# A four-layer graph network: where 60 scatters of output rows stand among the gathers

**Profile.** The page is one execution under the profiler, slowest core; times in us unless marked ns, Lnnn a source line. Parts: engine busy times, 40 slices in busy tenths (PEclk is TensorE's granted clock), DMA queues, the critical chain, the costliest instruction groups (busy, mean ns, idle before and its releaser), DMA issues.

```text
span 3427.7 us, 21197 instructions
## 1 busy us (share of the span) xinstructions
PE 974.9 (28%) x4012; PEld 635.3 (19%) x4012; DVE 1958.7 (57%) x4084; ACT 318.2 (9%) x580; POOL 2409.6 (70%) x2248
## 2 busy tenths in 40 slices
PE   8936223134450222200000006653330032123300
PEld 2215222122230111000000005542330032111100
DVE  9958555783347557856122528886884243277710
ACT  4002100011110111000000002221110000000000
POOL 7777770477745774676566677777778777777776
PEclk9965555555655655555555555556775555555655
DMA  7252110110001010300011202221003100000000
GB/s 260 80 198 62 37 22 10 36 35 18 17 20 45 23 23 23 124 14 18 24 19 19 83 23 67 73 67 54 12 11 56 38 12 12 12 11 11 11 10 10
DMA packets 161771, 145.90 MB, mean 43 GB/s; under 512 B 104857, under 2 KB 145891, under 8 KB 160214
## 3 DMA queue, kind: packets, MB, share of 16 engines
q1 hardware_dynamic: 90134, 111.72, 9.7%
q0 software_dynamic: 71488, 32.78, 5.6%
HBM read 56.56 MB, written 88.71 MB: 42 GB/s over the span
## 4 chain that ended last, share of the span: by engine, by line
POOL 53%; issue 22%; DVE 12%; PE 5%; DMA 4%; DVEq 3%; ACT 1%; POOLq 1%; SPq 0%
POOL arena L981 24%; POOL arena L1025 7%; POOL out_dram L1112 6%; POOL t_pair L1116 6%; POOL out_dram L1135 6%; POOL t_source_last L1060 2%; POOL live_rows L998 2%; PE products L806 1%; DVE arena L1359 1%; DMA arena<-in_x_dram 1%; POOL second_rows L1053 1%; DVE arena L1358 1%; DVEq L1147 1%; PE turned L798 1%; DVEq L1150 1%
## 5 line engine op out<-in xcount | busy, mean ns | idle before, releaser
L981 POOL DMA_INDIRECT arena<-t_x,dst_rows_early x392 | 448.1, 1143 | 179.8 <-issue 119.1
L1112 POOL DMA_INDIRECT out_dram<-arena,out_dst_i x196 | 218.1, 1113 | 68.1 <-issue 61.5
L1116 POOL DMA_INDIRECT t_pair<-arena,place_i x196 | 210.2, 1072 | 72.6 <-issue 62.2
L798 PE MATMUL turned<-identity,staged 128*128 128x128 f32 (+1 forms) x302 | 77.1, 428 | 607.1 <-DVEq L1150 606.3
L1135 POOL DMA_INDIRECT out_dram<-arena,index_i x196 | 200.0, 1021 | 64.0 <-issue 62.1
L981 POOL DMA_INDIRECT arena<-node_rows,src_i x196 | 199.9, 1020 | 61.6 <-issue 59.4
L981 POOL DMA_INDIRECT arena<-t_x,src_i x196 | 199.0, 1015 | 59.7 <-issue 59.7
L981 POOL DMA_INDIRECT arena<-t_gcn,dst_rows_early x196 | 196.2, 1001 | 61.8 <-issue 61.8
L981 POOL DMA_INDIRECT dst_rows_early<-in_x_dram,place_i x196 | 196.8, 1004 | 60.4 <-issue 59.4
L998 POOL DMA_INDIRECT live_rows<-dst_rows_early,index_i x64 | 82.0, 1281 | 134.0 <-issue 134.0
L1238 DVE TENSOR_REDUCE mean<-arena 128x28 f32 (+1 forms) x49 | 53.1, 1084 | 215.3 <-POOLq L984 139.6
(11 more groups left out here) (557 smaller groups left out, 3568.9 us busy)
## 6 DMA issues: line engine op xcount, KB each, us to landing
node_rows<-arena SPq DMA_DIRECT2D x2, 7056.0 KB, 28.8
arena<-in_x_dram SPq DMA_DIRECT2D x28, 448.0 KB, 3.4
out_dram<-arena SPq DMA_DIRECT2D x28, 448.0 KB, 2.5
t_x<-arena SPq DMA_DIRECT2D x4, 3136.0 KB, 17.1
t_own<-arena SPq DMA_DIRECT2D x2, 3528.0 KB, 11.5
staged<-in_x_dram SPq DMA_DIRECT2D x14, 448.0 KB
t_second<-arena SPq DMA_DIRECT2D x2, 3136.0 KB
t_x<-staged SPq DMA_DIRECT2D x14, 448.0 KB, 2.5
```

The lines of the kernel that those rows point to most:

```text
L798: i = nc.tensor.transpose(psT[0:gw, g * P:g * P + n], hc[0:n, g * gw:(g + 1) * gw], ident[0:n, 0:n])
L981: pool.indirect_dma_start(cols(t), None, table, offs(t, i)).then_inc(chunk_sem[c], 16)
L1112: pool.indirect_dma_start(out, offs(t, idx_outd), B[:, t, :], None, bounds_check=N - 1, oob_is_err=False).then_inc(scat, 16)
L1116: pool.indirect_dma_start(t_pair, offs(t, idx_pos), XD[:, t, :], None, bounds_check=SLOTS - 1, oob_is_err=False).then_inc(S["pair_scattere ...
```

**Timings so far.**

| what | value |
|---|---|
| time, median of 3 runs | 3419.71 us (3417.62 to 3427.17) |
| time of the profiled execution | 3429.47 us |
| its span | 3427.7 us |
| GpSimd (POOL) busy | 2409.6 us, 70% |
| VectorE (DVE) busy | 1958.7 us, 57% |
| TensorE (PE) busy | 974.9 us, 28% |
| share of the chain that ended last | POOL 53%, issue 22%, DVE 12% |
| L981, gather of `t_x1` and `t_x2` rows, x392 | 448.1 us, 1143 ns each |
| L1112, `scatter_out`, x196 | 218.1 us, 1113 ns each |
| L1135, output rows of attention, x196 | 200.0 us, 1021 ns each |

**Task.**

```python
edge_index = jnp.stack([src, dst])
h = jnp.maximum(_layernorm(x, axis=-1), 0.0)
x = x + _L0_gnn_ref(h, edge_index, L0_gnn_W1, L0_gnn_b1, L0_gnn_W2, L0_gnn_b2)   # two GCN convolutions
h = jnp.maximum(_layernorm(x, axis=-1), 0.0)
x = x + _L1_gnn_ref(h, src, dst)                                                 # ten propagation steps
h = jnp.maximum(_layernorm(x, axis=-1), 0.0)
x = x + _L2_gnn_ref(h, edge_attr_2, L2_gnn_weight, edge_index)                   # spline convolution
h = jnp.maximum(_layernorm(x, axis=-1), 0.0)
x = x + _L3_gnn_ref(h, edge_index, L3_gnn_w, L3_gnn_fc_w, L3_gnn_fc_b, L3_gnn_bias)  # attention, 4 heads
return x
```

**Modification.** The first call of `scatter_out` takes 74 columns in place of 14, and the second, between the two gathers, takes none. VectorE's wait for 74 columns and everything else stay as they are.

```diff
-OUT_SPLIT = (14, 74)
+OUT_SPLIT = (74, 74)
```

**Predicted.** GpSimd, issuing one indirect transfer after another, was taken to bound the kernel. 77.3 + 34 + 4.5 = 116 us in place of 98.1, about 18 us more, gave 3437 us, range 3428 to 3443.

**After the run.** About level: a run takes 0.49% more time than it did.

| | before | after |
|---|---|---|
| median | 3421.84 us (6 runs, 3417.62 to 3427.17) | 3439.14 us (6 runs, 3434.54 to 3442.51) |
| ratio | 1 | 1.0049, 95% interval 1.0036 to 1.0062 |
| span of the profiled execution | 3427.7 us | 3437.7 us |
| GpSimd busy | 2409.6 us | 2386.9 us |
| VectorE waits for the scatters of 74 columns | 60.2 us | none |

A forecast was written before the change was run, and what follows sets the result against it.

The forecast's parts named there:

- The 77.3 us in front of the second-layer gather: GpSimd before the second-layer gather: 60 moved scatters at 1.29 us each cost 77.3 us, nothing taken off beside the spline stage.
- The gap: GpSimd between second- and third-layer gathers: nothing to do from 2628.2 until the table is stored at about 2662.5, 34 us.
- The stall behind it: First third-layer gather: VectorE's last pass, 2660.51 to 2667.20, should hold it for another 4.5 us.
- What it replaced: Between the gathers before: 98.1 us, 77.3 for scatters and 20.8 for landing and stalls; 116 us after, about 18 more.
- The freed wait of VectorE: VectorE's attention-source stage no longer waits for scatters; no gain counted, as GpSimd never waits for that stage.
- The other side: Scatters suffer much less from VectorE's spline work than gathers, and the store ends sooner: 3418 us; chance of faster 0.03.

**Why the prediction was right.**

**The main cause.** The scatters had filled the time in which GpSimd, the engine that sets the end, must wait for the store of the third-layer table. Taken out of there, they leave GpSimd idle for 33.3 us and then stalled for 5.7 us on one VectorE pass, 39.0 us where the kernel before had lost 20.8 us besides the scatters themselves. The difference, 18.2 us, stands behind the 17.3 us that the kernel became slower. With 20 of the 60 columns put back between the gathers, the kernel took 3421.73 us, as before the change; with 9 put back, 3426.97; with none, 3439.14.

**The 77.3 us in front of the second-layer gather.** The prediction had the 60 scatters cost as much in front of the gather as between the gathers, at 1.29 us each, with nothing taken off for the neighbourhood of the spline stage. The traces agree: the stretch up to the end of the second-layer gather, less 1.29 us for each scatter in it, is 284.7 us after the change, and 288.7 and 283.6 us with the scatters at their old place (the kernel before, and the same with half of the third-layer table stored earlier). The 5 us between these two are more than any effect of the place that these traces show; an effect below 5 us stays open.

**The gap.** Predicted at 34 us, from the last gather's end to the table in memory; the change was followed by a wait of 33.3 us for that store. Two small errors nearly cancel in this: the table lay in memory 32.3 us after the gather's end, because the store ended some 1.8 us sooner without the scatters, and GpSimd started 1 us later than that, which the prediction had not counted (estimates from the DMA engines' busy share). The prediction took the end of the store from the DMA engines' busy share, not from the store's row in the timeline, whose 23.4 us would have given a gap of 26 us, and that would have been 7 us too short. When the changed kernel stored one half of the table already before the spline stage, the wait fell to 11.7 us and the time to 3426.07 us, so it is the store that GpSimd waited for.

**The stall behind it.** The prediction had the first third-layer gather held by VectorE's last long pass for 4.5 us; measured were 5.7 (6.67 us for a gather of 0.94), as it started earlier within the pass. The Trainium skill, GPSIMD Engine Reference, section Specifications, says that GpSimd's SBUF interfaces are shared with VectorE and contended by VectorE instructions in a 2-port performance mode or with two inputs in SBUF, the on-chip memory. The trace agrees for this pass: VectorE's addition at L1224 reads two tiles of SBUF and takes 6.69 us, and the gather issued within it ended 0.8 us after it. It does not for the scans at L1216, which read two tiles as well: beside them a gather took 0.1 us longer, in the changed kernel with half of the table stored earlier.

**What it replaced.** The prediction set 98.1 us of before (77.3 for the scatters, 20.8 for landing and three stalls) against 116 us. Two of the three stalled scatters took 6.49 and 6.83 us; the prediction points at a third without its row, which is this one of the kernel before:

```profile
2653.80 7.13 POOL L1112 DMA_INDIRECT out_dram<-arena,out_dst_i  x1 [0.31 <-issue]
```

Measured after the change: from the end of the last second-layer gather at 2698.84 to the second third-layer gather at 2739.10, less one interval of 1.25 us between gathers, and with the 77.3 us: 39.0 + 77.3 = 116.3 us. The difference of 18 us stands beside 17.3 measured (the interval of the ratio gives 12 to 21) and 16.8 from the stretch behind the gather in the traces.

**The freed wait of VectorE.** VectorE waited 60.2 us for the 74 columns before the change and not at all after it. The prediction gave this no worth, as GpSimd never waits for that stage. That holds: with 20 of the 60 columns put back this wait was 8.7 us in place of 60.2, and the time was that of before, 3421.73 us.

**The other side.** Faster would have needed scatters that suffer less beside the spline stage than gathers, and a shorter store. The first does not show, by the 284.7 us above. The second is there but small: the store ended about 29.6 us after its issue, where it had taken about 31.4 us before, 1.8 us against a loss of 17.3.

**What to carry to other kernels.**

Work that can stand anywhere in the program of the limiting engine is worth most where that engine would otherwise wait; before moving it, look for the wait that it covers, which no row of the profile shows as long as it is covered. It need not be more than fills the hole: here 20 of 60 columns did it, and 9 left a wait of 14.9 us. Read the length of such a hole from when the transfer has landed (the DMA engines' busy share falling), not from the transfer's row on its queue.

**What the runs showed of the hardware.**

- The two stores of the table move 3136 KB each, and they are not alike. The half from `XS`, whose rows of 32 floats lie 36 floats apart, ran at 144 to 150 GB/s and took about 25 us to land; the half from a dense tile ran at 401 GB/s, and GpSimd waited 11.7 us for it, landing of the last gather included. Of the first, 18582 packets carried 2.38 MB in 17 us, 128 bytes each; the second went in 128 pieces of 25 KB. The Trainium skill, DMA: Bandwidth & Descriptors, section Specifications, gives 512 bytes as the smallest transfer that reaches line rate. The trace agrees: the pieces of 128 bytes ran at less than half the rate of the dense half. So with the half from `XS` stored earlier GpSimd waited 11.7 us and not the 18 us that two equal halves would have left.
- A GpSimd transfer issued beside VectorE's 32 scans takes 1.04 to 1.08 us in place of 0.94 us for a gather, while one issued 0.4 to 2.5 us into a pass of 6.69 us over two tiles waits for all that is left of the pass (5.10 to 7.13 us). One issued 0.01 us after the start of such a pass was not held (0.94 us). Short instructions can do it too: in the kernel before, 32 instructions at L2265 of some 0.57 us each followed one another for 15.88 us; the gather issued 2.2 us into them took 14.50 us and ended 0.8 us behind the last, while the one ahead of it took 1.29 us. Why these hold a gather and the 32 scans of 0.54 us each do not stays open.
- GpSimd's stretch from the first scatter to the end of the second-layer gather, with 14 scatters in it, took 306.8 us in the kernel before and 301.7 us in the same kernel with half of the table stored earlier. The early store does not explain it: with 74 scatters in the stretch the kernel that had it took 2.6 us longer, not less. Of the 5 us, 1.5 are the one gather held by the instructions at L2265 (14.50 and 12.97 us here, 11.56 to 14.64 us in the six traces). So a single pair of traces can't settle 5 us in this stretch.
